# Layer 2 of a two-layer graph network: the first four quads gather from a partly zero copy of a table, and TensorE adds the rest by one-hots of the source

### Which function is being tuned?

```python
def _cgconv(x, src, dst, edge_attr, Wf, bf, Ws, bs, gamma, beta, rmean, rvar):
    z = jnp.concatenate([x[dst], x[src], edge_attr], axis=-1)
    msg = jax.nn.sigmoid(z @ Wf + bf) * jax.nn.softplus(z @ Ws + bs)
    n = x.shape[0]
    summed = jax.ops.segment_sum(msg, dst, num_segments=n)
    cnt = jax.ops.segment_sum(jnp.ones((dst.shape[0],), x.dtype), dst, num_segments=n)
    out = summed / jnp.maximum(cnt, 1.0)[:, None]
    out = (out - rmean) * jax.lax.rsqrt(rvar + BN_EPS) * gamma + beta
    return out + x

h = jnp.maximum(_layernorm(x, axis=-1), 0.0)
x = x + cgconv_2(cgconv_1(h))
```

### What does the change do?

Beside table B of layer 2, a copy `b_early` is stored for chunks 0 to 19; its last five chunks (20 to 24) are zeros, written at the start. Chunk k is stored one quad earlier than before (`BEHIND`), and chunk 19 right after the last quad's window loads of layer 1, ahead of the first edge loads of layer 2. The gathers of quads 0 to 3 of layer 2 read `b_early` and wait for its stores alone; those of quad 4 wait for the whole of table B. For these four quads VectorE compares the sources, broadcast to all partitions, with the row numbers of each of the five open chunks (`picks`, 128 x 512 each, five a quad), and TensorE adds five products a tile, one for each open chunk, 20 a quad, whose right side is the chunk's rows of B on chip (`open_b`). The last chunks' rows of B are therefore put into the staging buffers, and clearing the sums moves from GpSimd to ScalarE.

```diff
-BEHIND = 11
+BEHIND = 10
+EARLY = 4
+KNOWN = SINGLE - 1
+OPEN = CH - KNOWN
...
+        src_b = soft.rearrange("p h t f -> p h (t f)").bitcast(I32)
+        raw_picks = raw[:].rearrange("p (i t) f -> p i (t f)", t=TQ)
+        picks_at = [raw_picks[:, i] for i in range(6)] + [picks_more[:, i] for i in range(2)]
+        picks_at += [turned_counts[:], stage[:, 3].rearrange("p s z -> p (s z)")]
+
+        def pick(n, j):
+
+            return picks_at[n % 2 * OPEN + j]
+
+        def rest_b(j):
+
+            return stage[:, 1 + j // 2, j % 2, :]
+
+        def open_b(j):
+
+            return stage[:, KNOWN % NS, 1, :] if j == 0 else rest_b(j - 1)
...
             def store_next(k):
                 sp.wait_ge(next_rows, k + 1)
+                if k < KNOWN:
+                    sp.dma_start(b_early[k * P:(k + 1) * P, :], stage[:, k % NS, 1, :]).then_inc(staged_out[k % NS], 16)
...
+            sp.wait_ge(acc_zero, 1)
+            sp.dma_start(b_early[KNOWN * P:, :].rearrange("(c p) z -> p c z", p=P),
+                         acc[:, 0, 0:OPEN * Z].rearrange("p (c z) -> p c z", z=Z)).then_inc(zeros_out, 16)
...
+                        if l == 0 and n in (QUADS // 2, QUADS // 2 + 1):
+                            sources(sp, n - QUADS // 2)
+                        if l == 1 and n in (1, 3):
+                            q = 2 + n // 2
+                            sp.wait_ge(picks_ready, (q - 1) * OPEN)
+                            sources(sp, q)
+                    late = [k for k in range(SINGLE) if DUE[k] + BEHIND >= QUADS]
+                    for k in late:
+                        if l == 1 or k < KNOWN:
+                            store(k)
                     if l == 0:
                         for m in range(QUADS, QUADS + ES):
                             sp.wait_ge(z_mm, m - ES + 1)
                             edges(m)
-                    for k in range(SINGLE):
-                        if DUE[k] + BEHIND >= QUADS:
-                            store(k)
+                        store(KNOWN)
...
                         elif l == 1 and n == 0:
+                            pool.wait_ge(zeros_out, 16)
                             for i in range(NS):
-                                pool.wait_ge(staged_out[i], 32 * len(range(i, SINGLE, NS)))
+                                pool.wait_ge(staged_out[i], 48 * len(range(i, KNOWN, NS)))
+                        elif l == 1 and n == EARLY:
+                            for i in range(NS):
+                                pool.wait_ge(staged_out[i], staged(i + NS * len(range(i, SINGLE, NS))))
                             pool.wait_ge(rest_b_out, 32)
...
-                                gath(slot(m))[:, k, :], None, b_tables[l],
+                                gath(slot(m))[:, k, :], None, b_early if l == 1 and n < EARLY else b_tables[l],
...
-                if l == 0:
-                    pool.wait_ge(nodes_ready, UNITS)
-                    nc.gpsimd.memset(acc[:, 0, :], 0.0).then_inc(acc_zero, 1)
...
+                    def open_products(k):
+
+                        for j in range(OPEN):
+                            nc.tensor.matmul(ps_z[m % 2][:, k, :], pick(n, j)[:, k * P:(k + 1) * P],
+                                             open_b(j), start=j == 0, stop=False)
+
+                    if early:
+                        pe.wait_ge(picks_ready, (n + 1) * OPEN)
+                        if n == 0:
+                            pe.wait_ge(next_rows, SINGLE)
+                            pe.wait_ge(rest_b_act, REST - 1)
+                            pe.wait_ge(rest_b_dve, 1)
+                        open_products(0)
+                        open_products(2)
...
-                    for k in range(tiles(m)):
+                    for k in (0, 2, 1, 3) if early else range(tiles(m)):
+                        if early and k % 2:
+                            open_products(k)
                         mm = nc.tensor.matmul(ps_z[m % 2][:, k, :], left[:, m % ES, k * P:(k + 1) * P],
-                                              right[:, m % ES, k // TG, :], start=True, stop=not from_raw)
+                                              right[:, m % ES, k // TG, :], start=not early, stop=not from_raw)
...
+                if l == 0:
+                    act.wait_ge(nodes_ready, UNITS)
+                    nc.scalar.copy(acc[:, 0, :], zero[:].to_broadcast((P, NP))).then_inc(acc_zero, 1)
...
+                def picks(n):
+
+                    for j in range(OPEN):
+                        dve.wait_ge(src_in[n % 2], 16 * (n // 2 + 1))
+                        if n >= 2:
+                            dve.wait_ge(z_mm, QUADS + n - 1)
+                        nc.vector.tensor_scalar(pick(n, j), src_b[:, n % 2, :], open_ids[:, j:j + 1],
+                                                None, ALU.is_equal).then_inc(picks_ready, 1)
...
                 def fast():
+                    if l == 1:
+                        dve.wait_ge(staged_out[3], staged(3 + NS * len(range(3, SINGLE, NS))))
+                        for n in range(2):
+                            picks(n)
+                        edge_weights()
...
                             hots(m + 2)
+                        if l == 1 and n + 2 < EARLY:
+                            picks(n + 2)
```

More of the change, by code:

```diff
@@ L98, in group, with build @@
     return range(a, b), slice(a * P, b * P)
-def build(nc, x, src_first, src_cols, dst_cols, dst_row, dst_first, edge_t, w_node_in, w_edge_in, bias_in, bn_in, out):
+def build(nc, x, src_first, src_cols, src_row, dst_cols, dst_row, dst_first, edge_t, w_node_in, w_edge_in, bias_in, bn_in, out):
     ctx = ExitStack()
@@ L114, in build @@
         b_tables = [nc.dram_tensor(f"b_table{l}", (NP, Z), F32).ap() for l in range(2)]
+        b_early = nc.dram_tensor("b_early", (NP, Z), F32).ap()
         x_rows = sb("x_rows", [P, CH, F])
@@ L155, in build @@
         zero = sb("zero", [P, 1])
+        open_ids = sb("open_ids", [P, OPEN])
+        picks_more = sb("picks_more", [P, 2, QE])
         raw_i = sb("raw_i", [P, RAW], I32)
@@ L308, in build @@
         out_rows = sem("out_rows")
+        zeros_out = sem("zeros_out")
+        src_in = [sem(f"src_in{i}") for i in range(2)]
+        picks_ready = sem("picks_ready")
         rest_mm = sem("rest_mm")
@@ L353, in staged, with sources @@
         def staged(k):
-            return 32 * (k // NS)
+            return sum(48 if q < KNOWN else 32 for q in range(k % NS, k, NS))
+        def sources(eng, n):
+            eng.dma_start(src_b[:, n % 2, :], src_row[None, n * QE:(n + 1) * QE].to_broadcast((P, QE)))\
+                .then_inc(src_in[n % 2], 16)
         def first_then_rest(eng, body, n):
@@ L482, in layer @@
                         sp.dma_start(b_tables[1][at, :].rearrange("(c p) z -> p c z", p=P),
-                                     last_rows[:, j:j + 2, 1, :]).then_inc(rest_b_out, 16)
+                                     stage[:, 1 + j // 2, :, :]).then_inc(rest_b_out, 16)
                     sp.wait_ge(rest_a_rows, REST)
@@ L487, in layer @@
                     for i in range(NS):
-                        sp.wait_ge(staged_out[i], 32 * len(range(i, SINGLE, NS)))
+                        sp.wait_ge(staged_out[i], staged(i + NS * len(range(i, SINGLE, NS))))
                     sp.wait_ge(rest_a_out, 16)
@@ L663, in z_products @@
                     m = n + l * QUADS
+                    if m >= 2:
+                        pe.wait_ge(z_ready, m - 1)
+                    early = l == 1 and n < EARLY
+                    from_raw = l == 0 and n < R
+                    def open_products(k):
[10 more added lines that the diff above has]
+                        open_products(2)
                     pe.wait_ge(low_ready, m + 1)
@@ L667, in z_products @@
                     pe.wait_ge(win_in[m % ES], loads(m, GQ))
-                    if m >= 2:
-                        pe.wait_ge(z_ready, m - 1)
-                    from_raw = l == 0 and n < R
                     if from_raw:
@@ L926, in layer @@
                 for j in range(REST - 1) if l == 0 else ():
+                    if j % 2 == 0:
+                        i = 1 + j // 2
+                        act.wait_ge(staged_out[i], staged(i + NS * len(range(i, SINGLE, NS))))
                     act.wait_ge(rest_mm, j + 1)
-                    nc.scalar.copy(last_rows[:, j, 1, :], bank[j][:, 0:Z]).then_inc(rest_b_act, 1)
+                    nc.scalar.copy(rest_b(j), bank[j][:, 0:Z]).then_inc(rest_b_act, 1)
+                if l == 0:
+                    act.wait_ge(nodes_ready, UNITS)
+                    nc.scalar.copy(acc[:, 0, :], zero[:].to_broadcast((P, NP))).then_inc(acc_zero, 1)
             def ending():
@@ L960, in _ @@
             nc.vector.tensor_scalar(ident[:], iota_f[:], part_f[:], None, ALU.is_equal).then_inc(ident_ready, 1)
+            for j in range(OPEN):
+                nc.vector.tensor_scalar(open_ids[:, j:j + 1], part_f[:], float((KNOWN + j) * P), None, ALU.add)
```

(6 more changed lines are left out.)

### What did one profiled run look like?

One profiled execution on the slowest core, in us unless ns is written; L12 is line 12 of the kernel. 1 busy time (PEld: TensorE's weight loads), 2 busy tenths in 40 slices (PEclk: granted clock), 3 DMA queues, 4 the chain that ended last, 5 costly groups with the idle time before them and its releaser, 6 DMA issues. The chain is left out here.

```text
span 1022.8 us, 18296 instructions
## 1 busy us (share of the span) xinstructions
PE 783.2 (77%) x3918; PEld 627.4 (61%) x3918; DVE 794.3 (78%) x1733; ACT 763.7 (75%) x1286; POOL 744.5 (73%) x812
## 2 busy tenths in 40 slices
PE   3888778787787879798858777777777778777766
PEld 2767667666665656576637665656666556665555
DVE  7759999998877877888847777777677777776776
ACT  4858999998877776778637777777777777777765
POOL 7577777777777777777467777777777777777773
PEclk9989999999889997989777979797787888888997
DMA  7966787887667676768457666666666666666672
GB/s 195 300 184 203 204 209 205 219 211 212 195 197 202 199 202 183 220 189 228 143 153 187 192 186 182 186 187 187 183 185 188 190 187 192 184 192 189 189 194 75
DMA packets 121607, 197.10 MB, mean 193 GB/s; under 512 B 26849, under 2 KB 71446, under 8 KB 121494
## 3 DMA queue, kind: packets, MB, share of 16 engines
q0 software_dynamic: 37152, 100.98, 36.1%
q1 hardware_dynamic: 68902, 69.60, 23.2%
q10 hardware_dynamic: 15440, 25.31, 8.1%
HBM read 181.07 MB, written 14.71 MB: 191 GB/s over the span
## 5 line engine op out<-in xcount | busy, mean ns | idle before, releaser
L677 PE MATMUL ps_z<-right,left 128*128 128x256 f32 x1564 | 465.0, 447 | 123.0 <-ACT left L864 111.3
L536 POOL DMA_INDIRECT work<-b_table,src_i x384 | 363.5, 947 | 125.0 <-issue 114.6
L677 PEld LDWEIGHTS ps_z<-right,left 128*128 128x128 f32 x1564 | 328.1, 220 | 197.8 <-ACT left L864 130.0
L536 POOL DMA_INDIRECT gath_high<-b_table,src_i x374 | 354.0, 946 | 116.4 <-issue 112.7
L879 ACT ACTIVATE work<-work 128x1024 f32<-128x1024 f32 x196 | 206.7, 1055 | 197.4 <-DVE work L1125 178.5
L704 PEld LDWEIGHTS ps_s<-hot,msg 128*128 128x128 f32 x1564 | 225.6, 209 | 143.6 <-DVE msg L1146 136.6
L704 PE MATMUL ps_s<-hot,msg 128*128 128x64 f32 x1564 | 235.4, 295 | 90.0 <-DVE msg L1146 89.6
L1125 DVE TENSOR_TENSOR work<-ps_z,work 128x1024 f32<-128x1024 f32 x96 | 117.1, 1220 | 79.0 <-DMA work<-b_table,src_i 69.8
L1125 DVE TENSOR_TENSOR work<-ps_z,gath_high 128x1024 f32<-128x1024 f32 x94 | 114.2, 1214 | 75.9 <-DMA gath_high<-b_table,src_i 57.2
L1134 DVE SCALAR_TENSOR_TENSOR ps_t<-ps_t,work 128x512 f32<-128x512 f32 x196 | 136.2, 695 | 12.6 <-issue 5.1
L1146 DVE TENSOR_TENSOR msg<-work,ps_t 128x512 f32<-128x512 f32 x196 | 133.4, 680 | 12.1
(11 more groups left out here) (125 smaller groups left out, 367.0 us busy)
## 6 DMA issues: line engine op xcount, KB each, us to landing
left<-in_edge_t SPq DMA_DIRECT2D x196, 128.0 KB
right<-a_table SPq DMA_DIRECT2D x392, 64.0 KB
dst_b<-in_dst_row ACTq DMA_DIRECT2D x193, 128.0 KB
work<-b_table,src_i POOLq DMA_INDIRECT x384
gath_high<-b_table,src_i POOLq DMA_INDIRECT x374
b_table<-stage SPq DMA_DIRECT2D x21, 128.0 KB
a_table<-stage SPq DMA_DIRECT2D x21, 128.0 KB
b_table<-work SPq DMA_DIRECT2D x4, 640.0 KB, 3.9
```

The lines of the kernel that those rows point to most:

```text
L536: nc.gpsimd.indirect_dma_start(gath(slot(m))[:, k, :], None, b_tables[l], bass.IndirectOffsetOnAxis(ap=src_i[:, t:t + 1], axis=0)).then_in ...
L677: mm = nc.tensor.matmul(ps_z[m % 2][:, k, :], left[:, m % ES, k * P:(k + 1) * P], right[:, m % ES, k // TG, :], start=True, stop=not from_raw)
```

### How fast was the old version?

| what | before |
| --- | --- |
| time, median of 3 runs | 1025.32 us (1024.54 to 1026.08) |
| time of the profiled execution | 1024.65 us |
| its span | 1022.8 us |
| granted TensorE clock, mean over the span | 0.884 of full |
| busy: TensorE, VectorE, ScalarE, GpSimd | 783.2, 794.3, 763.7, 744.5 us |
| gathers of B (`L536`): 758 of 946 to 947 ns | 717.5 us busy, 241.4 us idle just before them, of which 227.3 us is issue |
| `add_z` (`L1125`): idle time ahead of it ended by a gather | 127.0 us over both layers |

### What did the forecast say?

The prediction took GpSimd's gathers to set the pace of both layers: 1025.3 us, less 19.5 for the gap, plus 3 of stall and 2 for incomplete recovery and a late last store, gives 1010.8 us, range 1005 to 1019.

### Did it help?

Run time went down by 1.7%.

| what | before | after |
| --- | --- | --- |
| median of 4 runs each | 1024.93 us (1024.34 to 1026.08) | 1006.82 us (1006.62 to 1008.73) |
| ratio, 95% interval | | 0.9826 (0.9809 to 0.9843) |
| time of the profiled execution | 1024.65 us | 1008.73 us |
| its span | 1022.8 us | 1006.8 us |
| first gather of layer 1 | 40.85 us | 39.78 us |

The kernel became 18.1 us faster. The profiled execution of the changed kernel is the slowest of its four. The page after, of which four lines matter here: the span, each engine's busy time, VectorE's busy tenths and the granted clock, in 40 slices of 25.2 us.

The account below looks back on a forecast made before the run.

Parts of the forecast that it names:

- 5 us of costs: Added to the forecast time: 3 us of gather stall, and 2 us for an incomplete recovery and a late last store.
- The closed gap: On GpSimd between layer 1's last gather and layer 2's first: gathers would run on without a gap, -19.5 us.
- The wait of quad 4 for the last stores: Layer 2, after sixteen early gathers: a late last store of table B, within 2 us shared with incomplete recovery.
- a backlog not made up in time: VectorE in layer 2: incomplete recovery from eleven quads, 55 us, of backlog; within 2 us shared with the late store.
- A stall of 3 us at the gather of quad 15: GpSimd in layer 2: this gather needs quad 3's buffer, with quad 3 added near 578 us; +3 us.
- not near 525: Layer 2: TensorE's added products were to begin near 525 us, after ten picks on VectorE and the edge weights.
- 0.49 us a product: TensorE's added products: a quad's four take 1.95 us, so 20 take 10 us at full clock.
- The rival: TensorE at the lower clock through the added products: 24 us a quad, gathers stall 46 us, about 1052 us; slower 0.09.
- a delay of TensorE alone: Ten picks on VectorE, 0.4 to 0.7 us each, come before TensorE's added products begin in layer 2.

### Why was the prediction right, and which of its terms were not?

The prediction was 1010.8 us, from 1005 to 1019; measured were 1006.82 us, 18.1 us faster (ratio 0.9826, 0.9809 to 0.9843). That the forecast came within 4.0 us is in part luck: it held 5 us of costs that all but failed to come, and left out 1.3 to 3.5 us of another that came. The main cause is that GpSimd's gathers, which pace both layers at 1.25 us each, no longer stop between the layers. With the early release alone undone, so that layer 2's first gather waits for the whole of table B again, and the copy, the picks and TensorE's added products kept, the kernel took 1028.98 us, against 1007.37 for the changed kernel beside it; the first gather of layer 2 then came 19.6 us after the last of layer 1, where the changed kernel needs 1.25.

- **The closed gap, forecast as 19.5 us: right.** The step between the layers went from 20.76 to 1.25 us. The gain also scales with it: with two early quads in place of four, 8.9 us of the gap came back and the time rose by 8.0 us, to 1015.39.
- **The wait of quad 4 for the last stores, and a backlog not made up in time, forecast as 2 us together: too high.** Quad 4's first gather, the first that needs the whole table, waited 0 us in one trace of the changed kernel and 0.74 in another. The backlog was gone at 716 us, 275 us ahead of the last gather, as a quad was added each 3.9 us, at a granted clock of 1.00; 3.9 to 4.3 us had been assumed.
- **A stall of 3 us at the gather of quad 15, which needs quad 3's buffer: wrong.** There was none. TensorE began its added products at 522.46 us, not near 525. The first early quad took it 12.1 us, up to 534.59, and quads 1 to 3 came 10.4 to 11.3 us apart, not 13, as these lines of VectorE's timeline (their adds) show:

```profile
545.15 1.23 DVE L1196 TENSOR_TENSOR work<-ps_z,gath_high 128x1024 f32<-128x1024 f32 x1 [6.45 <-PE ps_z L739]
555.51 1.23 DVE L1196 TENSOR_TENSOR work<-ps_z,gath_high 128x1024 f32<-128x1024 f32 x1 [5.05 <-PE ps_z L739]
566.77 1.23 DVE L1196 TENSOR_TENSOR work<-ps_z,gath_high 128x1024 f32<-128x1024 f32 x1 [7.45 <-PE ps_z L739]
```

  Quad 3 was added by 568.0 us, and the gather of quad 15 was due at 577.84, so 9.8 us were to spare, 3.5 of them because slow gathers had put it off. The term was mis-sized by its price: 0.49 us a product came from four products that stand alone (1.95 us), while in a dense stream ten took 4.48 us, with a step of 0.43 us from one to the next (a product is listed as two instructions):

```profile
544.95 4.48 PE L716 MATMUL ps_z<-stage,raw 128*128 128x256 f32 x20
```

  TensorE's added work cost nothing at the end: without the 80 products the kernel took 1007.94 us, ratio 0.9829 (0.9799 to 0.9859), the same.
- **The rival, TensorE at the lower clock through the added products and a time of about 1052 us: did not come.** The granted clock was 0.85 from 520 to 540 us, when TensorE had just begun after a pause of 5.65 us, and 1.00 from 540 to 740, under the dense products and then the backlog.
- **Not foreseen: picks slow the engine that sets the pace.** The prediction priced the picks, VectorE's compares for the one-hots, as a delay of TensorE alone. Gathers beside them took up to 2.63 us in place of 0.95, and the gathers over 1.1 us gave back 3.5 us of the gain in one trace of the changed kernel and 1.3 in another. With the picks in a form that reads PSUM the gathers beside them took 0.94 to 0.95 us, though each pick took 734 ns in place of 475; the kernel took 1005.74 us, 1.6 us less than the changed kernel beside it, with intervals that overlap.

So the sum by what was measured is -19.5 us for the gap and +2.3 to 3.6 for the gathers of layer 2 (slow ones, and the wait of quad 4), a gain of 15.9 to 17.2 us. The medians gained 18.1 and, when the kernels were run again, 17.2; the interval of the first ratio allows 16.1 to 19.6. In the traces an earlier first gather of layer 1 and a longer end change the sum by less than 1 us each. What stays open is why the kernel with the release undone is 4.4 us slower than the one before: longer gathers account for 2.9 us in its trace, but that trace is of its fastest run, 1.3 us over the kernel before.

### What carries over to other kernels?

When one engine paces a whole kernel by a fixed cost per item, look for the places where it stands still, and price a change by the width of that pause. Work put on other engines to close it cost nothing here, as the buffers ahead of them held: 12 quads of 5.0 us, while quad 3, the latest, was added 48.6 us after its last gather had ended. Check, though, what such work does to the pacing engine itself, as the picks did here. Price a run of products by the step of a dense stream, not by the length of a short group.

### What did the runs show of the hardware?

An operation of VectorE can hold up gathers that GpSimd issues, and its form decides. A pick from SBUF to SBUF with one tensor input (128x512 in 475 ns; the two-input operations of that size take 682 to 696 ns, and the pick's own operation with its input in PSUM 685) made a gather beside it take up to 2.63 us; with a second input in PSUM (734 ns) gathers beside the picks stayed at 0.94 to 0.95 us. The picks are not alone in it: in three traces a gather of 1.19 us began when the last pick had ended, beside three copies of edge weights from SBUF to SBUF. And in the kernel before, three gathers beside 16 smaller one-input operations of this kind (128x128, 48.0 to 52.2 us) took 0.98 to 1.05 us. The Trainium skill, page "SBUF — State Buffer", section "SBUF: two separate sides", states that VectorE and GpSimd share one pair of SBUF ports as an exclusive lock, which a VectorE operation in a two-port mode holds for the whole instruction, so that GpSimd cannot write the descriptors of its DMAs meanwhile. If the first form runs in such a mode, for which its 475 ns against 734 speak but which no row names, gathers should suffer beside it and not beside the second; the traces agree.
